# The first two blocks of a gated recurrence layer: transposes on TensorE, and blocks 0 and 1 taken chunk by chunk together

## The diff under test

The eight tiles of blocks 0 and 1 are transposed by TensorE into PSUM, and VectorE multiplies by gamma as it moves them to `xhatT`; blocks 2 and 3 keep the DMA transpose. The units run as (0, 0..4), (1, 0..4), and then for c = 5, 6, 7 block 0 and block 1 in turn; the out projections of blocks 0 and 1 both follow (1, 7), that of block 2 still follows (3, 0). TensorE multiplies a 128x128 identity by itself 40 times before the first transpose and 12 times after each of the first two. The identity is a new input. The first weight load is issued when the first tile of x has landed, ahead of the first `root`. Loads of x wait for weights instead of products. The two products of a unit behind the scan are written to `kk` instead of a buffer of their own, and `y2` has a slot for each chunk of two blocks. Chunks 2 to 4 of the weights are loaded in five parts instead of two.

```diff
-PARTS = {c: ((0, 1), (1, 2), (2, 3), (3, 4), (4, 5)) if c < 2 else ((0, 2), (2, 5)) for c in range(NCH)}
+PARTS = {c: ((0, 1), (1, 2), (2, 3), (3, 4), (4, 5)) if c < 5 else ((0, 2), (2, 5)) for c in range(NCH)}
+PAIR = ([(0, c) for c in range(5)] + [(1, c) for c in range(5)]
+        + [(b, c) for c in range(5, NCH) for b in range(2)])
+TURN_AT = {(0, 3): (0, 1), (0, 4): (2, 3)}
+NORM_1 = {(0, 1): (0, 1), (0, 2): (2,), (0, 3): (3,)}
+APPLY_1 = {(0, 2): (0, 1), (0, 3): (2, 3)}
+NORM_2 = {(1, 2): (0,), (1, 3): (1,), (1, 4): (2,), (0, 5): (3,)}
+APPLY_2 = {(1, 3): (0,), (1, 4): (1,), (1, 7): (2, 3)}
+UNITS = PAIR + [(b, c) for b in range(2, NB) for c in range(NCH)]
...
 # tensor_program
+        def idle_products(n):
+            for _ in range(n):
+                pe.matmul(bank("q", 0, 0)[:, :128], ident[:, :], ident[:, :], start=True, stop=True)
+        def turn(b, t):
+            take("t", b, t)
+            pe.wait_ge(applied[1], NT * b + t + 1)
+            for kc in range(NCH):
+                ins = pe.transpose(
+                    bank("t", b, t)[:, :].bitcast(BF16)[:, kc * 128:(kc + 1) * 128],
+                    xn[:, t % 2, kc * 128:(kc + 1) * 128], ident[:, :])
+            ins.then_inc(full_of("t", b, t), 1)
         def project(b, c, lo=0, hi=L):
...
+                if c == 0 and m == 0 and b < 2:
+                    for t in range(lo // 128, hi // 128):
+                        wait_free(pe, "t", b, t)
...
+                if name == "a":
+                    for t in TURN_AT.get((b, c), ()):
+                        turn(1, t)
+                if (b, c, lo) == (0, 0, 0) and name in ("a", "q"):
+                    turn(0, 2 if name == "a" else 3)
...
+        pe.wait_ge(ident_in, 16)
+        idle_products(40)
+        turn(0, 0)
+        idle_products(12)
+        turn(0, 1)
+        idle_products(12)
         project(0, 0, 0, 256)
         project(0, 0, 256, 512)
-        for b in range(NB):
-            for c in range(NCH):
-                if (b, c) != (0, 0):
-                    project(b, c)
-                if c == 0 and b > 0:
-                    out_projection(b - 1)
+        for b, c in UNITS:
+            if (b, c) != (0, 0):
+                project(b, c)
+            if (b, c) == PAIR[-1]:
+                out_projection(0)
+                out_projection(1)
+            if (b, c) == (3, 0):
+                out_projection(2)
...
 # vector_program
+        def turned_tile(b, t):
+            if (b, t) == (0, 0):
+                ve.wait_ge(gam_in, 16)
+            wait_full(ve, "t", b, t)
+            ve.tensor_tensor(
+                xhatT[:, b, :, t * 128:(t + 1) * 128],
+                bank("t", b, t)[:, :].bitcast(BF16).rearrange("p (k n) -> p k n", n=128),
+                gam[:, :].unsqueeze(2).to_broadcast([128, NCH, 128]), OP.mult
+            ).then_inc(free_of("t", b, t), 1)
...
-        for h in range(2):
-            for s in range(2):
-                ve.wait_ge(turned[1][s], 16 * (h + 1))
-            for kc in range(5):
-                v = xhatT[:, 0, kc, h * 256:(h + 1) * 256]
-                ve.tensor_scalar_mul(v, v, gam[:, kc:kc + 1]).then_inc(gam_v, 1)
...
+            if (b, c) == PAIR[-1]:
+                residual(0)
+                residual(1)
+            if (b, c) == (3, 0):
+                residual(2)
...
 # scalar_program
+            if (b, c) == PAIR[-1]:
+                for t in range(NT):
+                    apply(2, 0, t, x1, x2n)
+                times_gamma(2)
+                for t in range(NT):
+                    apply(2, 1, t, x1, x2n)
...
 # gpsimd_program
+        po.dma_start(ident[:, :], id_d[:, :]).then_inc(ident_in, 16)
+        po.wait_ge(xin_in[0], 16)
+        load_weights(0, 0)
         for t in range(NT):
             root(1, 0, t)
-            load_weights(0, t)
-        load_weights(0, 4)
+            load_weights(0, t + 1)
...
 # sync_program
+        for t, c in enumerate((1, 1, 2, 3)):
+            sp.wait_ge(w_in[c, 4], 16)
+            sp.wait_ge(applied[1], t + 1)
+            load_x(1, t)
+        for t in range(NT):
+            sp.wait_ge(applied[1], NT + t + 1)
+            load_x(2, t)
+        for t in range(NT):
+            reload(0, t)
+        for t in range(NT):
+            turn(1, 2, t)
+        for t in range(NT):
+            sp.wait_ge(applied[1], 2 * NT + t + 1)
+            load_x(3, t)
+        for b in range(2):
             for t in range(NT):
-                reload(b, t)
+                spill(b, t)
+                turn(2, b, t)
+                if t > 0:
+                    reload(b + 1, t - 1)
+            reload(b + 1, NT - 1)
```

More of the change, by code:

```diff
@@ L19 @@
 PAD = 16
-PARTS = {c: ((0, 1), (1, 2), (2, 3), (3, 4), (4, 5)) if c < 2 else ((0, 2), (2, 5)) for c in range(NCH)}
[L24 to L29, removed]
+PARTS = {c: ((0, 1), (1, 2), (2, 3), (3, 4), (4, 5)) if c < 5 else ((0, 2), (2, 5)) for c in range(NCH)}
[7 more added lines that the diff above has]
+UNITS = PAIR + [(b, c) for b in range(2, NB) for c in range(NCH)]
+POS = {u: n for n, u in enumerate(UNITS)}
+GROUPS = [("t", 0, _t) for _t in range(NT)]
+for _b, _c in UNITS:
+    for _m in MATS:
+        GROUPS.append((_m, _b, _c))
+        if _m == "a" and (_b, _c) in TURN_AT:
+            GROUPS += [("t", 1, _t) for _t in TURN_AT[_b, _c]]
+    if (_b, _c) == PAIR[-1]:
+        GROUPS += [("o", 0, i) for i in range(8)] + [("o", 1, i) for i in range(8)]
+    if (_b, _c) == (3, 0):
+        GROUPS += [("o", 2, i) for i in range(8)]
 for _b in range(NB):
@@ L48, in build_program @@
     gam_d = nc.dram_tensor("gamma", [128, NCH], F32, kind="ExternalInput")
+    id_d = nc.dram_tensor("ident", [128, 128], F32, kind="ExternalInput")
     mu_d = nc.dram_tensor("mu", [128, 2 * NCH], F32, kind="ExternalInput")
@@ L96, in build_program @@
     ss = sb("ss", [128, 2, L], F32)
-    yy = sb("yy", [128, 2, L], F32)
     sg = sb("sg", [128, 2, L], F32)
     xf = sb("xf", [128, NT, D], F32, at=T0)
-    y2 = sb("y2", [128, NCH + 1, L], BF16)
+    y2 = sb("y2", [128, 2 * NCH, L], BF16)
+    ident = sb("ident", [128, 128], BF16)
     gam = sb("gam", [128, NCH], F32)
@@ L117, in build_program @@
     wf_in = [sem("wf_in%d" % i) for i in range(3)]
-    small_in = sem("small_in")
+    gam_in = sem("gam_in")
+    mu_in = sem("mu_in")
+    ident_in = sem("ident_in")
     xin_in = [sem("xin_in%d" % t) for t in range(NT)]
@@ L129, in build_program @@
     applied = {w: sem("applied%d" % w) for w in (1, 2)}
-    gam_v = sem("gam_v")
     gam_s = sem("gam_s")
@@ L159, in y2_slot @@
     def y2_slot(b, c):
-        return NCH if c == 0 and b % 2 else c
+        return NCH * (b % 2) + c
     def mixed(b, j):
@@ L178, in project @@
                     pe.wait_ge(w_in[c, m], 16)
+                if c == 0 and m == 0 and b < 2:
+                    for t in range(lo // 128, hi // 128):
+                        wait_free(pe, "t", b, t)
                 for kc in range(NCH):
[L180 to L187, removed]
+                    if c == 0 and m == 0 and b >= 2:
+                        pe.wait_ge(gam_s, NCH * (b - 2) + kc + 1)
                     ins = pe.matmul(
@@ L196, in out_projection @@
                 pe.wait_ge(wo_in, 16)
-            pe.wait_ge(y2_done, NCH * (b + 1))
+            pe.wait_ge(y2_done, POS[b, NCH - 1] + 1)
             for i in range(8):
@@ L264, in statistics @@
             ve.bn_aggr(mv[w][:, t, :], bst[w][:, t, :]).then_inc(agg[w], 1)
+        def turned_tile(b, t):
[7 more added lines that the diff above has]
+            ).then_inc(free_of("t", b, t), 1)
         def unit(b, c):
-            u = NCH * b + c
+            u = POS[b, c]
             s = u % 2
@@ L275, in unit @@
                 ve.wait_ge(carried, min(u - 1, NCH * (NB - 1)))
+            if b > 0:
+                ve.wait_ge(carried, POS[b - 1, c] + 1)
             ve.tensor_tensor_scan(
@@ L278, in unit @@
                 OP.mult, OP.add).then_inc(scanned, 1)
+            for t in TURN_AT.get((b, c), ()):
+                turned_tile(1, t)
             wait_full(ve, "q", b, c)
             ve.wait_ge(scanned, u + 1)
-            if u >= 2:
-                ve.wait_ge(y2_done, u - 1)
-            ve.tensor_tensor(yy[:, s, :], ss[:, s, :], bank("q", b, c)[:, :], OP.mult).then_inc(free_of("q", b, c), 1)
+            ve.tensor_tensor(kk[:, s, :], ss[:, s, :], bank("q", b, c)[:, :], OP.mult).then_inc(free_of("q", b, c), 1)
             ve.wait_ge(sg_done, u + 1)
             wait_free(ve, "q", b, c)
-            ve.tensor_tensor(yy[:, s, :], yy[:, s, :], bank("g", b, c)[:, :], OP.mult).then_inc(free_of("g", b, c), 1)
+            ve.tensor_tensor(kk[:, s, :], kk[:, s, :], bank("g", b, c)[:, :], OP.mult).then_inc(free_of("g", b, c), 1)
         def residual(b):
@@ L319, in vector_program @@
         ve.memset(xh2T[:, :, PAD - 1:PAD], 0.0).then_inc(ready_v, 1)
-        for t in range(NT):
+        for t in range(3):
             statistics(1, 0, t, xin)
-        ve.wait_ge(small_in, 32)
```

(138 more changed lines are left out.)

## The computation

```python
x = x + attn(layernorm(x));  x = x + ffn(layernorm(x))      # x: [8, 2048, 1024], f32

def attn(x):
    x = rmsnorm(x) * gamma
    q, k, v, g = x @ wq, x @ wk, x @ wv, x @ wg
    a = sigmoid(x @ wa)
    y = q * scan(h_t = a_t * h_{t-1} + k_t * v_t)            # along the sequence
    return (y * silu(g)) @ wo

def ffn(x):                                                  # x_prev: x shifted by one row
    r = sigmoid(mix(x, x_prev, mu_r) @ W_r.T)
    return r * (square(relu(mix(x, x_prev, mu_k) @ W_k.T)) @ W_v.T)
```

## Where the time went without the edit

| | |
|---|---|
| time, two runs | 576.65 and 617.21 us |
| the profiled execution's own time | 573.09 us |
| its span (core 2, the slowest) | 571.4 us |
| spans of the eight cores | 546.2 to 571.4 us |
| granted TensorE clock, by core | 0.960 to 0.983 |
| PE busy | 499.3 us, 87% |
| DVE, ACT, POOL busy | 259.8, 187.1, 165.6 us |
| HBM read, written | 60.83, 14.68 MB |

### Its profile

The page is one execution under the profiler, slowest core; times in us unless marked ns, Lnnn a source line. Parts: engine busy times, 40 slices in busy tenths (PEclk is TensorE's granted clock), DMA queues, the critical chain, the costliest instruction groups (busy, mean ns, idle before and its releaser), DMA issues.

```text
span 571.4 us, 7465 instructions; the slowest of 8 cores (546.2 to 571.4 us)
## 1 busy us (share of the span) xinstructions
PE 499.3 (87%) x2298; PEld 230.6 (40%) x2344; DVE 259.8 (45%) x366; ACT 187.1 (33%) x287; POOL 165.6 (29%) x245
## 2 busy tenths in 40 slices
PE   0500099999999999999999999999999999999997
PEld 0300054444444444444444444444444444444443
DVE  4000044444653644744454767675763572571012
ACT  2200021326132235232344244335361551641311
POOL 3800012232122222221321222125233633633531
PEclk9955589999999999999999999999999999999999
DMA  8999995308160128241041487974125304301012
GB/s 182 163 182 168 177 182 160 75 18 283 67 185 1 37 39 295 87 135 20 18 112 74 125 244 147 153 143 148 20 55 185 111 38 148 112 37 75 38 49 99
DMA packets 48375, 65.51 MB, mean 115 GB/s; under 512 B 35664, under 2 KB 35664, under 8 KB 47824
## 3 DMA queue, kind: packets, MB, share of 16 engines
q1 hardware_dynamic: 44592, 46.16, 27.0%
q0 software_dynamic: 3744, 18.88, 19.4%
HBM read 60.83 MB, written 14.68 MB: 132 GB/s over the span
## 4 chain that ended last, share of the span: by engine, by line
PE 86%; DMA 6%; another core or an unknown queue 5%; issue 1%; DVE 0%; ACT 0%; POOL 0%; DVEq 0%; POOLq 0%; SPq 0%; ACTq 0%
PE pp L188 48%; PE pp L233 19%; PE pp L216 10%; PE pp L202 10%; DMA xhatT<-xn 6%; DMA xin<-x 1%; ACT xn L367 0%; DVE bst L262 0%; DVE rs L317 0%; DVE x L355 0%; POOL rstd L462 0%; DVE xhatT L329 0%; POOL nmr L464 0%; DVE mv L264 0%
## 5 line engine op out<-in xcount | busy, mean ns | idle before, releaser
L188 PE MATMUL pp<-xhatT,wA 128*128 128x512 bf16 (+1 forms) x1295 | 279.9, 376 | 66.9 <-DVE xhatT L329 65.5
L188 PEld LDWEIGHTS pp<-xhatT,wA 128*128 128x128 bf16 x1320 | 130.4, 99 | 215.5 <-issue 66.9
L491 POOL TENSOR_TENSOR y<-yy,sg 128x512 bf16<-128x512 f32 x32 | 42.6, 1330 | 99.5 <-DVE yy L286 99.5
L233 PE MATMUL pp<-wF_v,ksq 128*128 128x512 bf16 x252 | 57.5, 379 | 0.2
L233 PE MATMUL pp<-wF_r,xr 128*128 128x512 bf16 x250 | 57.4, 379 | 0.3
L216 PE MATMUL pp<-xk,wF_k 128*128 128x512 bf16 x251 | 55.6, 379 | 0.3
L202 PE MATMUL pp<-wo,y 128*128 128x512 bf16 x250 | 55.6, 379 | 0.3
L317 DVE TENSOR_TENSOR rs<-pp,rs 128x512 f32<-128x512 f32 x32 | 21.9, 690 | 73.1 <-PE pp L233 73.1
L271 DVE TENSOR_TENSOR kk<-pp,kk 128x512 f32<-128x512 f32 x32 | 22.0, 688 | 69.9 <-ACT kk L380 51.8
L489 POOL COPY carry<-ss 128x1 f32<-128x1 f32 x24 | 4.4, 183 | 153.7 <-DVE ss L276 153.7
L515 POOL TENSOR_TENSOR xf<-xf,rs 128x512 f32<-128x512 f32 x24 | 31.1, 1299 | 51.2 <-DVE rs L317 51.1
(11 more groups left out here) (32 smaller groups left out, 306.2 us busy)
## 6 DMA issues: line engine op xcount, KB each, us to landing
xin<-x SPq DMA_DIRECT2D x16, 512.0 KB, 8.7
x<-x SPq DMA_DIRECT2D x16, 512.0 KB, 6.5
out<-x SPq DMA_DIRECT2D x15, 512.0 KB, 3.0
xf<-out SPq DMA_DIRECT2D x12, 512.0 KB, 4.3
out<-xf SPq DMA_DIRECT2D x12, 512.0 KB, 2.9
wA<-w_attn POOLq DMA_DIRECT2D x6, 768.0 KB, 37.6
wA<-w_attn POOLq DMA_DIRECT2D x6, 512.0 KB, 33.1
wA<-w_attn POOLq DMA_DIRECT2D x10, 256.0 KB, 8.3
```

The lines of the kernel that those rows point to most:

```text
L188: ins = pe.matmul(bank(name, b, c)[:, lo:hi], wA[:, c, m, kc * 128:(kc + 1) * 128], xhatT[:, b % 2, kc, lo:hi], start=(kc == 0), stop=(kc ...
L233: ins = pe.matmul(bank(name, b, i)[:, :], src[:, kc, t * 128:(t + 1) * 128], w[:, kc * D + h * 512: kc * D + (h + 1) * 512], start=(kc == ...
L491: po.tensor_tensor(y2[:, y2_slot(b, c), :], yy[:, u % 2, :], sg[:, u % 2, :], OP.mult).then_inc(y2_done, 1)
```

## On the chip

The edit saved 6.1% of the run time.

The changed kernel takes 538.1 us (median of six executions, 537.2 to 539.2), the kernel before 573.1 us (median of nine, 568.8 to 576.7); the ratio is 0.939, 95% interval 0.935 to 0.943. The profiled execution took 537.23 us with a span of 535.7 us on core 0, and the eight cores lie between 530.5 and 535.7 us, where they lay between 546.2 and 571.4.

The account below looks back on a forecast made before the run. TensorE was taken as the limit from 72.8 us on, with weights limiting next. Minus 46.1, minus 3 and plus 4 us were put at an ideal 524; waits of 3 and 2 us gave span 529, time 530 us, range 522 to 547.

Parts of the forecast that it names:

- The hole of 46.1 us: TensorE stands until 72.80 us in unit (0, 0), behind DMA transposes queued among weight loads; filling it gives minus 46.1 us.
- The first products start at about 16 us, minus 3: At the start, sixteen short PE passes and two VectorE operations replace 7.26 us of two DMA transposes: minus 3 us.
- The 64 transposes cost 4 us, 60 ns each: On TensorE, the added transposes cost about 60 ns each, estimated from 219 ns for 512 columns: plus 4 us in all.
- The weights cost 3 us of waits: Weights limit next: 7.5 us a chunk against 8.8 us of matmuls a unit, x loads in between; 3 us allowed.
- Two out projections in a row cost 2 us: Each reload of x hangs on a store and a norm; 28 us of projections and eight banks give slack: 2 us.
- The forecast way to a slower kernel: Behind unit (1, 7), eight tiles' add, store, norm and reload run serially, 96 us against 28 of matmuls: 595 us; slower: chance 0.02.
- Taking blocks 0 and 1 by pairs lets the weights keep up: Five chunks are needed by about 55 us, then five units need none, so only 3 us of waits are allowed.
- the 5 us of waits: Added to the ideal 524 us: 3 us of waits for weights and 2 us at the two out projections.

## Review

### Why the prediction was right, and where it was off

The main cause is the one forecast: the DMA transposes of block 0 stood among the weight loads, and TensorE stood behind them, for 46.1 us on the slowest core. Transposed by TensorE they no longer do, and the kernel went from 573.1 to 538.1 us. On TensorE a tile costs 0.45 us, and nothing of it goes through the DMA queues. With the weight loads of the kernel before merely held back until the transposes had landed, their longest took 11.7 us instead of 51.7, this hole was gone, and the kernel took 556.2 us; with block 0's transposes given back to the DMA engines in the changed kernel, it took 560.8 us, and 22.6 us of its 35 us gain went. The hole was not the same on every core, 17.6 to 46.1 us, and the metric counts the longest: the core with 17.6 us went from 546.2 to 535.7 us, the median of the eight from 564.7 to 533.2. The Trainium skill, "DMA: Bandwidth & Descriptors", section "Queues, rings and completion order", says that each DMA engine goes round between the queues that have work for it, a packet at a time. No run here shows these turns; what the traces show is a transposing DMA landing in 3.1 us (median) over the whole kernel before and in 15.8 us (median) beside the queued weights, and the 51.7 us of the longest are not worked out from the rule.

Point by point:

- *The hole of 46.1 us, in which TensorE waits for the third and fourth normed tile, goes.* It did. It was replaced by waits of 2.87 us (weights), 4.05 and 0.3 us (normed tiles), which is 4 us more than the 3 us allowed.
- *The first products start at about 16 us, minus 3.* This step failed: they started at 19.14 us, against 19.38 before. TensorE waited for its identity, 32 KB that took 9.0 us to land, until 10.94 us, and then ran the 40 identity products ahead of the first transpose, to 15.2 us, though the normed tile had been there since 9.2. Without those products they started at 15.4 us on one core, where they had at 17.9, but the first 24 products then took 2.5 us longer. The sum had no term for the identity or its products.
- *The 64 transposes cost 4 us, 60 ns each.* Nearly right: 0.45 us for eight, 56 ns each; 16 of them stand ahead of the first products, so the others add 2.7 us. And 512 columns take 215.9 ns (27.63 us for the 128 of two out projections), not 219, as some records are missing from a group's count. The Trainium skill, "TensorE: Matmul & The Clock Gate", section "Wait — 56ns, not 53.3ns?", gives 55.6 and 215.7 ns for 128 and 512 columns at the full clock; the trace agrees.
- *The weights cost 3 us of waits.* Too small, for two reasons. GpSimd issues the weights in order behind a norm, whose statistics VectorE reached only behind two turned tiles: the DMA share was 0.19 between 15 and 24 us. With the statistics first the kernel took 533.0 us in a single execution, 5 us less. And the last load of x of block 1 was gated on the weights of chunk 3, so its tile came 4.05 us late; with the gate one chunk earlier the kernel took 535.7 us, though on one core 3.1 us of waits for weights came in its place.
- *A wait costs what it lasts; the sum has no term for the clock.* It costs more: behind the 4.05 us the granted clock was 0.63 for 3.5 us and 0.90 for 4, another 1.7 us, and behind the 2.87 us it was 0.79 for 8 us, again 1.7. On the other side, the first 40 products (of 256 columns) took 7.33 us before the change and the 40 behind the hole 5.91 us, where the changed kernel runs 24 such in 2.61 us, 109 ns each; so some 4.5 us of slow products went away with the hole and the cold start, and the sum has no term for them either.
- *Two out projections in a row cost 2 us.* They cost 1.1 on the slowest core: TensorE ran through both and into unit (2, 0), and waited once, at 213 us, for a copy of ScalarE. The forecast way to a slower kernel, eight tiles' stores and reloads one after the other, did not show.
- *Taking blocks 0 and 1 by pairs lets the weights keep up.* It does, and is a small part of the gain: with the blocks in plain order the kernel took 542.7 us, 4.6 more.

The forecast's sum does not add up as it stands: 571.4 - 46.1 - 3 + 4 is 526.3 us and not 524, and with the 5 us of waits 531.3 and not 529. With what was measured on the slowest core of each kernel it is 571.4 less 46.1 for the hole, 0.2 for the start and 4.5 for the slow products, plus 2.7 for the transposes, 7.2 for the waits, 3.4 for the clock behind them and 1.1 at the out projections: 535.0 us, against a span of 535.7. The 0.7 us left over were not followed further. So the mechanism was right and the gain forecast too large, 43 us against 35; that the two clock terms the sum left out, 3.4 us lost and 4.5 us won, nearly cancel is luck.

### What to carry to other kernels

A small transfer that the critical engine waits for must not be queued beside megabytes of loads that can wait: either hold the loads back, or make the small thing on an engine, and then look at the next such transfer, since holding the loads back for block 0 moved the wait to block 1. Once the DMA engines are full and TensorE keeps pace with them, what counts is when the first load is issued: follow the issuing engine back through every in-order wait ahead of it. Filling products that keep the clock up must not stand ahead of work that others wait for; here they gained 2.5 us on the first 24 products, and leaving them out was still 2.7 us faster by the median core.

### What the runs showed of the hardware

- A DMA transpose of one 128x1024 tile took 3.1 us (median over the kernel) and up to 51.7 us beside queued weight loads; the cores of that kernel had holes of 17.6 to 46.1 us from it, a spread that no run here explains.
- With the DMA engines full, the changed kernel moved 191 to 217 GB/s in windows between 35 and 95 us, weights and x together, where the kernel before moved 174 to 182 between 30 and 86 us, with transposes among the weights for most of it. Between 27 and 35 us, with the engines as full, the changed kernel moved only 147. How much of that is the mix of transfers was not measured.
- A load of 32 KB, the very first that GpSimd issued, took 9.0 us to land, beside four loads of 512 KB.
- TensorE's granted clock fell behind short waits: 1.00 in the 4.5 us with a wait of 4.05 us in it and 0.63 in the 3.5 us behind; with that wait gone it stayed at 1.00. Behind waits for weights of nearly the same length it fell on one core and not on another of the same execution: between 27 and 30 us it was 0.70 on core 2, which had waited 2.20 us, and 1.00 on core 5, which had waited 2.25.
- The slow start of TensorE does not show in the profile's granted clock: without the identity products the first 24 products took 211 ns each, with them 109 ns, and the granted clock reads 1.00 in both.
